# Reordering the first two chunks of a fused MoE kernel: one half of the tokens goes through both chunks first, with smaller first loads

## The edit

Four things are done together.

- The first half of the tokens goes through chunk 0 and chunk 1 before the second half goes through chunk 0. For that the gate of chunk 1, first half, goes to the bank `gate1`, and that of chunk 0, second half, to `gate0`.
- The loads are issued in that order, and the first ones are halved: the gate weights of chunk 0 (128 KB) and then its up weights (128 KB), the first 256 columns of the first block of x (128 KB) and then the other 256. Chunk 1's weights are issued behind them and wait for nothing. The load of the router's logits goes from ACT's queue to SP's, the second block of x the other way.
- DVE splits the first gate weights, the first 256 columns, the rest of that block and the up weights in that order; the first half of chunk 0 on PE has the order in which these parts come, with the first pass cut in two at column 256. ACT and DVE have the remaining steps of chunks 0 and 1 in the new order.
- Seven warm-up matmuls instead of ten.

```diff
-WARM_UP = 10
+WARM_UP = 7
+FIRST = 256
@@ SP
-            load_gate_up(0, SHARED)
-            load_x0(1, 0)
+            sp.dma_start(gu_raw[:, 0, G0:G1 + 1, :]..., w_gate_up[SHARED, 0][:, 2 * P:]).then_inc(gate0_in, 16)
+            sp.dma_start(gu_raw[:, 0, U0:U1 + 1, :]..., w_gate_up[SHARED, 0][:, 0:2 * P]).then_inc(gu_in[0], 16)
+            sp.dma_start(logits...).then_inc(cond_in, 16)
+            load_gate_up(1, SHARED)
             load_x0(1, 1)
             for k in range(KT):
                 sp.wait_ge(x0_in[k][1], 16)
-            load_gate_up(1, SHARED)
             load_down(0, SHARED)
             load_gate_up(2, SHARED)
@@ ACT
-                act.activation(gelu[:, t, :], (bank_x, bank_z)[t][:], ACT.Gelu_apprx_tanh).then_inc(gelu_done[t], 1)
+                gate = (bank_x, bank_z)[t if c >= PLAIN else c]
+                act.activation(gelu[:, t, :], gate[:], ACT.Gelu_apprx_tanh).then_inc(gelu_done[t], 1)
...
-            act.dma_start(xblock(0, 0, 0), xT[0, 0, :, 0, :]).then_inc(x0_in[0][0], 16)
+            act.dma_start(xblock(0, 0, 0)[:, :FIRST], xT[0, 0, :, 0, :FIRST]).then_inc(x00_in, 16)
+            act.dma_start(xblock(0, 0, 0)[:, FIRST:], xT[0, 0, :, 0, FIRST:]).then_inc(x0_in[0][0], 16)
+            act.dma_start(xblock(0, 1, 0), xT[0, 0, :, 1, :]).then_inc(x0_in[1][0], 16)
             act.dma_start(xblock(0, 0, 1), xT[0, 1, :, 0, :]).then_inc(x0_in[0][1], 16)
-            act.dma_start(logits...).then_inc(cond_in, 16)
             act.wait_ge(zeros_done, 1)
             act.activation(table_scratch[:], zeros[:, 0:1], ACT.Exp)
-            split_x0(R1, 0, 0)
+            act.wait_ge(xbh_done, 1)
             split_x0(R2, 1, 0)
+            act.wait_ge(guh_done, 1)
+            act.wait_ge(gu_in[1], 16)
+            act.copy(gu_high[:, 1, 0:4, :], gu_raw[:, 1, 0:4, :]).then_inc(guh_done, 1)
             split_x0(X01, 0, 1)
             split_x0(R3, 1, 1)
...
             gelu_step(0, 0)
-            act.wait_ge(guh_done, 1)
-            gate_up_high(1)
             split_sum(0, 0)
+            gelu_step(1, 0)
             hidden_high(0, 0)
             down_high(0)
+            split_sum(0, 1)
             gelu_step(0, 1)
-            split_sum(0, 1)
+            hidden_high(1, 0)
+            split_sum(0, 2)
             hidden_high(0, 1)
             gate_up_high(2)
-            split_sum(0, 2)
-            gelu_step(1, 0)
             gelu_step(1, 1)
             down_high(1)
-            hidden_high(1, 0)
             hidden_high(1, 1)
@@ DVE
-            dve.wait_ge(gu_in[0], 16)
-            dve.tensor_copy(gu_high[:, 0, 0:4, :], gu_raw[:, 0, 0:4, :]).then_inc(guh_done, 1)
-            gate_up_low(0)
+            first_high(G0, gate0_in, gate0h_done)
+            dve.wait_ge(x00_in, 16)
+            dve.tensor_copy(xb_high[0][:, R1, :FIRST], xblock(0, 0, 0)[:, :FIRST]).then_inc(x00h_done, 1)
+            first_low(G0, gate0h_done, gate0l_done)
+            dve.wait_ge(x0_in[0][0], 16)
+            dve.tensor_copy(xb_high[0][:, R1, FIRST:], xblock(0, 0, 0)[:, FIRST:]).then_inc(xbh_done, 1)
+            first_high(U0, gu_in[0], guh_done)
+            first_low(U0, guh_done, gul_done)
+            dve.wait_ge(x00h_done, 1)
             split_x(0, R1, xblock(0, 0, 0))
             split_x(0, R2, xblock(0, 1, 0))
+            gate_up_low(1)
...
             x_sum(0, 0)
+            x_sum(0, 1)
             hidden_step(0, 0)
-            gate_up_low(1)
-            x_sum(0, 1)
+            split_sum(0, 0)
             hidden_low(0, 0)
             down_low(0)
-            split_sum(0, 0)
+            hidden_step(1, 0)
+            x_sum(0, 2)
             hidden_step(0, 1)
-            x_sum(0, 2)
+            hidden_low(1, 0)
             hidden_low(0, 1)
+            gate_up_low(2)
+            hidden_step(1, 1)
             split_sum(0, 1)
-            gate_up_low(2)
-            hidden_step(1, 0)
-            hidden_step(1, 1)
             x_sum(0, 3)
...
@@ PE, first half of chunk 0: twelve passes, the first cut in two
+                pe.wait_ge(gate0h_done, 1)
+                pe.wait_ge(x00h_done, 1)
+                one_pass(gate, gu_high, G0, high, R1, slice(0, FIRST), start=True)
+                pe.wait_ge(xbh_done, 1)
+                one_pass(gate, gu_high, G0, high, R1, slice(FIRST, TN))
+                pe.wait_ge(gate0l_done, 1)
+                one_pass(gate, gu_low, G0, high, R1)
                 pe.wait_ge(guh_done, 1)
+                one_pass(up, gu_high, U0, high, R1, start=True)
                 pe.wait_ge(gul_done, 1)
+                one_pass(up, gu_low, U0, high, R1)
+                pe.wait_ge(xbl_done, 1)
+                one_pass(gate, gu_high, G0, low, R1)
+                one_pass(up, gu_high, U0, low, R1)
+                pe.wait_ge(xbh_done, 2)
+                one_pass(gate, gu_high, G1, high, R2)
+                one_pass(gate, gu_low, G1, high, R2)
+                one_pass(up, gu_high, U1, high, R2)
+                one_pass(up, gu_low, U1, high, R2)
+                pe.wait_ge(xbl_done, 2)
+                one_pass(gate, gu_high, G1, low, R2, stop=True).then_inc(gate_done[0], 1)
+                one_pass(up, gu_high, U1, low, R2, stop=True).then_inc(up0_done, 1)
...
             first_half()
-            plain_half(0, 1, bank_z, acc[1][1], X01, R3, 3, up1_done)
             gate_up_ready(1)
-            plain_half(1, 0, bank_x, bank_y[1], R1, R2, 1, up0_done)
+            plain_half(1, 0, bank_z, bank_y[1], R1, R2, 1, up0_done)
+            plain_half(0, 1, bank_x, acc[1][1], X01, R3, 3, up1_done)
             down(0, 0, (0,))
             plain_half(1, 1, bank_z, bank_y[0], X01, R3, 3, up1_done)
             down(0, 1)
```

More of the change, by code:

```diff
@@ L181, in bass_moe_lora_masked_mixtures @@
         cond_in = sem("cond_in")
+        gate0_in = sem("gate0_in")
+        x00_in = sem("x00_in")
         x0_in = [[sem(f"x0_in{k}_{t}") for t in range(HALVES)] for k in range(KT)]
@@ L188, in bass_moe_lora_masked_mixtures @@
         zeros_done = sem("zeros_done")
+        gate0h_done = sem("gate0h_done")
+        gate0l_done = sem("gate0l_done")
+        x00h_done = sem("x00h_done")
         top_done = sem("top_done")
@@ L297, in load_g @@
                 sp.dma_start(g[:, q % GS, :], mix[:, q, :]).then_inc(g_in[q % GS], 16)
-            load_gate_up(0, SHARED)
-            load_x0(1, 0)
+            sp.dma_start(gu_raw[:, 0, G0:G1 + 1, :].rearrange("p k n -> p (k n)"), w_gate_up[SHARED, 0][:, 2 * P:]
+                         ).then_inc(gate0_in, 16)
+            sp.dma_start(gu_raw[:, 0, U0:U1 + 1, :].rearrange("p k n -> p (k n)"), w_gate_up[SHARED, 0][:, 0:2 * P]
+                         ).then_inc(gu_in[0], 16)
+            sp.dma_start(logits[:].rearrange("p b e -> p (b e)"),
+                         cond.rearrange("b e -> (b e)").unsqueeze(0).to_broadcast([P, BATCHES * EXPERTS])
+                         ).then_inc(cond_in, 16)
+            load_gate_up(1, SHARED)
             load_x0(1, 1)
@@ L406, in gate_up_high @@
                 s = c % WS
[L407 to L414, removed]
+                act.wait_ge(gusum_done, fast(c))
+                if c >= WS:
+                    act.wait_ge(up0_done, c - WS + 1)
+                act.copy(gu_high[:, s, 1:8, :], gu_raw[:, s, 1:8, :]).then_inc(guh_done, 1)
             def down_high(c):
@@ L520, in evict @@
                 act.activation(out, place, ACT.Identity, bias=bias).then_inc(final_out, 1)
-            act.dma_start(xblock(0, 0, 0), xT[0, 0, :, 0, :]).then_inc(x0_in[0][0], 16)
+            act.dma_start(xblock(0, 0, 0)[:, :FIRST], xT[0, 0, :, 0, :FIRST]).then_inc(x00_in, 16)
+            act.dma_start(xblock(0, 0, 0)[:, FIRST:], xT[0, 0, :, 0, FIRST:]).then_inc(x0_in[0][0], 16)
+            act.dma_start(xblock(0, 1, 0), xT[0, 0, :, 1, :]).then_inc(x0_in[1][0], 16)
             act.dma_start(xblock(0, 0, 1), xT[0, 1, :, 0, :]).then_inc(x0_in[0][1], 16)
-            act.dma_start(logits[:].rearrange("p b e -> p (b e)"),
-                          cond.rearrange("b e -> (b e)").unsqueeze(0).to_broadcast([P, BATCHES * EXPERTS])
-                          ).then_inc(cond_in, 16)
             act.wait_ge(zeros_done, 1)
             act.activation(table_scratch[:], zeros[:, 0:1], ACT.Exp)
-            split_x0(R1, 0, 0)
+            act.wait_ge(xbh_done, 1)
             split_x0(R2, 1, 0)
+            act.wait_ge(guh_done, 1)
+            act.wait_ge(gu_in[1], 16)
+            act.copy(gu_high[:, 1, 0:4, :], gu_raw[:, 1, 0:4, :]).then_inc(guh_done, 1)
             split_x0(X01, 0, 1)
@@ L834, in _, with first_high, first_low @@
             dve.memset(zeros[:], 0.0).then_inc(zeros_done, 1)
-            dve.wait_ge(gu_in[0], 16)
-            dve.tensor_copy(gu_high[:, 0, 0:4, :], gu_raw[:, 0, 0:4, :]).then_inc(guh_done, 1)
-            gate_up_low(0)
+            def first_high(block, landed, done):
+                dve.wait_ge(landed, 16)
```

(49 more changed lines are left out.)

## What the kernel has to compute

```python
def _gemma_mlp(x, gate_w, up_w, down_w):
    g = jnp.einsum('bsh,hi->bsi', x, gate_w)
    u = jnp.einsum('bsh,hi->bsi', x, up_w)
    return jnp.einsum('bsi,ih->bsh', jax.nn.gelu(g, approximate=True) * u, down_w)
...
x = x + _L0_cond_ref(...)   # MoE: shared expert + top 2 of 8, inner width 1024
x = x + _L1_cond_ref(...)   # base weight + LoRA, bias
x = x + _L2_cond_ref(...)   # mixture of masked weights, bias
x = x + _L3_cond_ref(...)   # the same again
```

## Where the time went without the edit

| | before |
|---|---|
| median of 3 runs | 389.27 us (389.2 to 389.45) |
| the profiled execution's own time | 389.44 us |
| its span in the trace | 387.6 us |
| PE busy | 383.9 us, 99% |
| DVE busy | 325.7 us, 84% |
| ACT busy | 263.3 us, 68% |
| chain that ended last | PE 99%, DVE 0%, issue 0% |
| granted TensorE clock | 1.00 in every stretch |

### Its profile

The page is one execution under the profiler, slowest core; times in us unless marked ns, Lnnn a source line. Parts: engine busy times, 40 slices in busy tenths (PEclk is TensorE's granted clock), DMA queues, the critical chain, the costliest instruction groups (busy, mean ns, idle before and its releaser), DMA issues.

```text
span 387.6 us, 5888 instructions
## 1 busy us (share of the span) xinstructions
PE 383.9 (99%) x1707; PEld 316.0 (82%) x1707; DVE 325.7 (84%) x523; ACT 263.3 (68%) x479; POOL 83.2 (21%) x152
## 2 busy tenths in 40 slices
PE   8999999999999999999999999999999999999997
PEld 4888888888888888888888888888888888888885
DVE  4988898899899888888978888998898877899874
ACT  6777567767767666675677667566766666777745
POOL 0446112211311321221131113112211122211000
PEclk9999999999999999999999999999999999999999
DMA  5662212312312232231221112221211111200014
GB/s 195 222 222 55 70 41 75 101 44 68 97 54 68 67 111 68 74 105 42 68 82 42 41 41 87 93 68 57 67 41 43 41 46 51 68 16 14 14 48 171
DMA packets 19856, 28.84 MB, mean 74 GB/s; under 512 B 2672, under 2 KB 9456, under 8 KB 19824
## 3 DMA queue, kind: packets, MB, share of 16 engines
q1 hardware_dynamic: 19248, 27.73, 22.8%
q10 hardware_dynamic: 576, 0.73, 0.5%
HBM read 26.36 MB, written 2.10 MB: 73 GB/s over the span
## 4 chain that ended last, share of the span: by engine, by line
PE 99%; DVE 0%; issue 0%
PE gate L938 12%; PE gate L940 12%; PE gate L939 12%; PE acc L938 11%; PE acc L940 11%; PE acc L939 11%; PE up_even L938 5%; PE up_even L940 5%; PE up_even L939 5%; PE up_odd L938 5%; PE up_odd L940 5%; PE up_odd L939 5%; PE up_odd L1056 1%; PE gate L956 0%; PE up_even L956 0%; PE up_even L966 0%
## 5 line engine op out<-in xcount | busy, mean ns | idle before, releaser
L426 ACT ACTIVATE gelu<-gate 128x512 f32<-128x512 f32 x96 | 58.1, 606 | 50.5 <-PE gate L940 50.4
L366 POOL TENSOR_TENSOR gu_raw<-gu_raw 128x256 f32<-128x256 f32 x47 | 35.0, 745 | 261.1 <-DVE h_low L675 243.5
L938 PE MATMUL gate<-xb_high,gu_high 128*128 128x512 f32 x194 | 75.5, 389 | 0.0
L940 PE MATMUL gate<-xb_low,gu_high 128*128 128x512 f32 x194 | 75.5, 389 | 0.0
L939 PE MATMUL gate<-xb_high,gu_low 128*128 128x512 f32 x194 | 75.5, 389 | 0.0
L938 PE MATMUL acc<-h_high,dn_high 128*128 128x512 f32 x192 | 74.8, 390 | 0.0
L939 PE MATMUL acc<-h_high,dn_low 128*128 128x512 f32 x192 | 74.8, 389 | 0.0
L940 PE MATMUL acc<-h_low,dn_high 128*128 128x512 f32 x192 | 74.7, 389 | 0.0
L681 DVE TENSOR_TENSOR gate<-gate,t 128x512 f32<-128x512 f32 x47 | 32.9, 699 | 32.5 <-ACT p L462 32.5
L646 DVE TENSOR_TENSOR gu_low<-gu_raw,gu_high 128x896 fp32r<-128x896 f32 (+1 forms) x49 | 53.4, 1091 | 0.2
L411 ACT CAST gu_high<-gu_raw 128x896 fp32r<-128x896 f32 x47 | 45.2, 961 | 0.0
(11 more groups left out here) (170 smaller groups left out, 669.0 us busy)
## 6 DMA issues: line engine op xcount, KB each, us to landing
gu_raw<-w_gate_up SPq DMA_DIRECT2D x48, 256.0 KB, 2.7
dn_raw<-w_down SPq DMA_DIRECT2D x48, 128.0 KB, 2.0
g<-mix SPq DMA_DIRECT2D x16, 256.0 KB, 3.0
x<-xT SPq DMA_DIRECT2D x2, 512.0 KB, 5.5
outT<-y SPq DMA_DIRECT2D x4, 256.0 KB, 2.0
x<-xT ACTq DMA_DIRECT2D x2, 256.0 KB, 4.3
x<-xT SPq DMA_DIRECT2D x2, 256.0 KB, 4.6
m<-masks SPq DMA_DIRECT2D x1, 512.0 KB
```

The lines of the kernel that those rows point to most:

```text
L366: step(pool.tensor_tensor(gu_raw[:, s, E1:E3 + 1, :], gu_raw[:, s, U1:G0 + 1, :], gu_raw[:, s, U0:U0 + 1, :].to_broadcast([P, 2, P]), ALU. ...
L426: act.activation(gelu[:, t, :], (bank_x, bank_z)[t][:], ACT.Gelu_apprx_tanh).then_inc(gelu_done[t], 1)
L938: pe.matmul(out, w_high, v_high, start=start, stop=False, skip_group_check=True)
L940: return pe.matmul(out, w_high, v_low, start=False, stop=stop, skip_group_check=True)
```

## Forecast, written ahead of the run

TensorE bounds the kernel, so only the head can give: DVE from 3.7 us, 2.2 us of splits, 1.8 us of matmuls and 0.1 handover make 7.8 against 8.63, 0.8 us less. Forecast 388.5 us, range 387.8 to 389.5.

## On the chip

The kernel now needs 0.76% more time.

The changed kernel takes 392.37 us, median of 6 runs (391.02 to 393.69); before, on the same chip, 389.33 us (389.11 to 389.56). The ratio is 1.0076, 95% interval 1.0056 to 1.0096: slower by 3.0 us, where 0.8 us less was forecast. The range (387.8 to 389.5) missed. The profiled execution took 391.02 us, the shortest of the six, with a span of 389.2 us.

What follows compares the result with a forecast made beforehand.

Steps and rivals of the forecast that it cites:

- the first half of chunk 0: Head of the kernel: all its matmuls through at 7.8 us against 8.63 before, 0.8 us less.
- the last term of the sum for the first half of chunk 0: TensorE in the head: eight matmuls behind DVE's last low part take 1.8 us, to 7.7.
- the low part of the first block: DVE in the head: takes 0.64 us, the last of 2.2 us of splitting work, ending at 5.9.
- DVE was forecast to start at 3.7 us: Head: 256 KB less to land first at 320 GB/s saves 0.8 us; DVE waited until 4.55 before.
- the first real matmul: TensorE in the head: starts near 4.3 us, against 5.50 before.
- no later wait: Behind the head: nothing stalls, so the 0.8 us should reach the end, 388.5 us.
- the GELU of chunk 0: Behind the head: frees its gate bank near 10.0 us, before TensorE wants it at 10.5.
- The rival named for slower: Head: fewer warm-ups and gaps keep TensorE slow, last eight matmuls cost 1.7 us more, 390.2 us; slower had 0.13.

## Looking back

### Why the prediction was wrong

**Main cause.** The second block of x (the other 128 features of the first half of the tokens) landed too late, and TensorE stood still for it. In the forecast the first half of chunk 0 was through at 7.8 us, 0.8 us earlier than before; in the trace it was 9.52 us, 0.9 later. TensorE had issued all it could do with the first block by 6.55 us, and the second block was split by ACT only at 7.31 us, because its load, issued at 1.68 us, took 5.56 us. Between 3.5 and 5.5 us the changed kernel moved 0.23 MB, the kernel before 0.79 MB. The wait and what followed from it cost 1.6 us in the fastest execution, which kept its full clock; the rest of the 3.0 us goes with a fall of TensorE's clock behind the wait, told below.

**What made the loads late.** About two thirds of the lost time go with one small load: the logits, 128 packets of 64 B, which the change moves from the end of ACT's queue into the middle of SP's. With it put last on SP's queue and nothing else changed, the kernel took 390.57 us instead of 392.4 (ratio to before 1.002 instead of 1.0076). Against the three runs of the changed kernel that kept a full clock (median 391.14 us) that is 0.6 us less; the rest goes with the lower clock, which none of its ten runs has. Put early in the kernel before, with nothing else changed, it cost 0.9 us (390.49 against 389.62) and made the blocks behind it in its queue 1.2 us later. What it held up in the changed kernel is SP's own queue: between 3.5 and 5.5 us that moved 0.04 MB with the logits in the middle and 0.30 with them last, while ACT's queue, which carries the second block of x, moved 0.20 and 0.26. That it makes the second block itself late is not shown: in the trace with the logits last, one of the longest of its ten runs, ACT split the block at 7.67 us. Two other traces, both with the logits last, had it early: at 5.82 us with whole instead of halved first loads, and at 5.47 us when SP issued chunk 1's weights, the fourth block of x and the logits only after it had landed. So the halved loads and the loads beside them make it late together, as far as single traces tell; which part each has in the time stays open. Why packets of 64 B that all read the same 64 B hold up the traffic around them was not tried.

**The step that failed** is the last term of the sum for the first half of chunk 0: that TensorE does the eight matmuls behind the low part of the first block of x in 1.8 us, to 7.7. The low part was ready at 5.67 us, and the eight were through at 9.52. The sum followed DVE and the first block only. Six of the eight matmuls use the second block, and its landing was never written into the sum, although the diff moves it from the second place of SP's queue to the third place of ACT's.

**What was right.** DVE was forecast to start at 3.7 us and started at 3.32; the first real matmul at 4.3, measured 3.96; the low part of the first block at 5.9, measured 5.67 (4.99 + 0.68). With chunk 1's weights, the fourth block of x and the logits held back until the second block had landed, the last matmul of the first half started at 7.49 us. So the arithmetic of this part holds where the data is there and TensorE runs at the 0.23 us per matmul that it counted with.

**The gain would not have reached the end.** The prediction saw "no later wait". Where the second block was early because SP's other loads were held back, TensorE then waited 1.76 us for chunk 1's weights, and the kernel took 391.0 us. With chunk 1 as the second job, its 256 KB of weights are needed at about 7.7 us; in the order of before TensorE did not touch them until 11.36 us:

```profile
11.36 0.39 PE L938 MATMUL gate<-xb_high,gu_high 128*128 128x512 f32 x1
```

The order of the change wants both the second block of x and these weights early, and starting earlier does not make them land earlier. In the traced changed kernel ACT's later steps were late too. The forecast had the GELU of chunk 0 free its bank near 10.0 us, before TensorE wants it at 10.5; it ran from 11.74 to 12.34 us, and TensorE started in the bank at 12.39. A second, smaller wait followed: the low part of the down weights is ready at 15.50 us and the first down projection starts at 15.60, 0.58 us behind the matmul ahead of it instead of 0.23. With whole first loads and the logits last, where ACT had the block at 5.82 us, that wait is gone, and the kernel lost nothing behind the first half of chunk 0 (1.07 us behind the kernel before there, 1.09 at the first down projection). So the new order of the later steps cost nothing there.

**The rival named for slower was half right.** It said that three fewer warm-ups and gaps would leave TensorE at the slow rate, 390.2 us. In the traced changed kernel the matmuls did start 0.43 us apart up to 6.55 us, but the wait for the second block ended last and hid it. Where the block was early and the first loads whole, it shows: the kernel took 390.36 us, and the seven matmuls from 5.79 to 8.76 us took 2.97 us instead of 7 x 0.227 = 1.59. Whether ten warm-ups would give that back was not tried.

The slow rate also cost in a form that was not foreseen: it came back after the wait. In an execution of 392.76 us TensorE had been at 0.23 us per matmul, stood empty for 2.3 us, and then ran at a granted clock of 0.50 (the 1.2 GHz level) until 12.6 us; nine matmuls took 3.76 us, in the execution of 391.02 us the same nine 2.30. Of the ten runs of the changed kernel on two chips seven have a mean granted clock of 0.991 to 0.996 and a median of 392.92 us, three have 1.00 and a median of 391.14 us. So where it happens it goes with about 1.8 us. Not all of that is the clock: in the execution of 392.76 us the second block was also split 0.9 us later (8.22 against 7.31), the low clock cost about 1.5 us, and about 0.5 of the two was won back by the first down projection, which no longer had to wait. The Trainium skill, page "TensorE: Matmul & The Clock Gate", section "What's actually happening", describes a gate that is at half rate by default and that activity releases. The traces agree: the clock is 0.50 behind the pause of 2.3 us and 1.00 again from 12.6 us on, with TensorE busy since 8.89.

Whether seven warm-ups instead of ten favour the fall of the clock is not settled. With ten, the changed kernel took 391.43 us and none of its four runs has the lower clock, though the traced one stood empty for 2.8 us; but the kernel before with only the logits moved, also with ten, has it in 2 of 10 runs (391.94 and 392.29 us, clock 0.995, against 390.32 to 390.75 in the other eight), and the changed kernel with the logits last, with seven, in none of ten (with whole first loads as well in one of six). Ten warm-ups do not bring the kernel back to before, so their number is not the main cause.

**The halved loads** have two sides. They start DVE at 3.32 us; with whole loads, the logits last, it starts at 4.32. But with the logits last in both, the second block of x was split at 7.67 us with halves and at 5.82 us with whole loads, from the same number of bytes. These are single traces of kernels whose runs vary by 1.6 to 2.1 us, and the times of the two do not differ (390.57 and 390.36 us), so only the direction is read from them. The whole loads leave TensorE empty for 0.86 us behind the seven warm-ups, and its matmuls then started 0.42 us apart until 8.35 us. How much of that the pause causes was not isolated.

The Trainium skill, page "DMA: Bandwidth & Descriptors", section "Queues, rings and completion order", says that SP's and ACT's queues run on the same 16 DMA engines. The same page of the Trainium skill, section "Why a DMA increments its semaphore by 16 and not by 1", says that a load counts as landed only when the last of its engines is done. What is seen here fits: with less in SP's queue the block on ACT's was split at 5.47 us instead of 7.67. No trace row here names the engine that came last.

### What to carry to other kernels

When loads are reordered for an earlier start, write down for every tile that is needed in the first microseconds its place in its queue and the bytes in flight ahead of and beside it, and set its landing against the time at which it is wanted; the first tile alone decides nothing. A load of many tiny packets belongs behind everything urgent, even if it carries only 8 KB. And a start that is earlier but then waits can cost twice: the wait itself, and the fall of TensorE's clock that may follow it.

### What the hardware showed that was not expected

- One load of 8 KB in 128 packets of 64 B, placed early, made the kernel before 0.9 us slower. With it in the middle of SP's queue the rate between 3.5 and 5.5 us was 117 GB/s, with it last 282, before the change 396; most of what came back with it last was in SP's own queue.
- The same load of the same kernel took different times in two executions: the second block of x was split at 7.31 us in one and at 8.22 in the other.
- The granted clock fell to 0.50 after TensorE had stood empty for 2.3 us and stayed there from about 9.2 to 12.6 us with TensorE busy throughout. One trace shows it; the mean granted clock (0.991 to 0.996) speaks for the same in 7 of 10 runs of that program. A pause of 2.8 us in the changed kernel with ten warm-ups left it at 1.00.
- In the first microseconds the column of the granted clock prints 1.00 while the warm-up matmuls start 0.43 us apart, the distance found later at a granted clock of 0.50. The first matmuls on real data show the same in the changed kernel, 0.43 us apart up to 6.55 us beside a 1.00. There the distances have to be read, not the column, and the 1.00 that the table of the kernel before has for every stretch does not hold for its warm-ups.
